# Expert units cut from two tables, with gate weights carried in the rows

**Profiler page.** One profiled execution on the slowest core, in us unless ns is written; L12 is line 12 of the kernel. 1 busy time (PEld: TensorE's weight loads), 2 busy tenths in 40 slices (PEclk: granted clock), 3 DMA queues, 4 the chain that ended last, 5 costly groups with the idle time before them and its releaser, 6 DMA issues.

```text
span 400.7 us, 9428 instructions
## 1 busy us (share of the span) xinstructions
PE 301.0 (75%) x2760; PEld 229.1 (57%) x2761; DVE 312.3 (78%) x884; ACT 219.4 (55%) x370; POOL 187.4 (47%) x234
## 2 busy tenths in 40 slices
PE   3767999898998989888777199998989989820000
PEld 1333675747566575665646188887979979720000
DVE  2899999999999999989956066775767767617995
ACT  1515666483856738576354176675757757520154
POOL 0000035162452606346267037686876878755820
PEclk9868999999999999999989689999999999975555
DMA  7201021120301212001018213222222232109233
GB/s 243 85 18 61 2 67 67 27 94 13 107 26 33 92 33 79 26 21 35 8 42 151 55 54 99 76 81 70 81 82 60 80 84 81 55 6 334 82 99 111
DMA packets 29530, 29.27 MB, mean 73 GB/s; under 512 B 4396, under 2 KB 25133, under 8 KB 29376
## 3 DMA queue, kind: packets, MB, share of 16 engines
q1 hardware_dynamic: 24960, 20.51, 18.2%
q0 software_dynamic: 4544, 8.44, 6.8%
HBM read 17.22 MB, written 12.62 MB: 74 GB/s over the span
## 4 chain that ended last, share of the span: by engine, by line
DVE 45%; PE 33%; issue 9%; DMA 4%; ACT 4%; POOL 3%; SPq 1%; DVEq 0%; POOLq 0%; ACTq 0%
PE ps L550 14%; PE ps L566 13%; DVE inverse L835 7%; DVE relu L1174 3%; DVE state L776 3%; DVE state L804 2%; PE ps L528 2%; DVE state L795 2%; POOL sorted_x L1270 2%; DVE bst L1181 2%; DVE gated L841 1%; DVE both L827 1%; DVE aq L817 1%; DVE diff L780 1%; DMA sorted_x<-rows,slot 1%
## 5 line engine op out<-in xcount | busy, mean ns | idle before, releaser
L1304 POOL DMA_INDIRECT routed_y<-ys,unit_id x78 | 82.6, 1059 | 22.8 <-issue 21.5
L1270 POOL DMA_INDIRECT sorted_x<-rows,slot x64 | 71.2, 1113 | 19.0 <-issue 18.7
L454 PEld LDWEIGHTS ps<-sh_raw,hid 128*128 128x128 f32 x512 | 65.2, 191 | 15.2 <-ACT hid L649 6.2
L454 PE MATMUL ps<-sh_raw,hid 128*128 128x128 f32 x512 | 67.4, 277 | 3.9 <-ACT hid L649 3.9
L1154 DVE TENSOR_SCALAR hid_h<-hid 128x512 f16<-128x512 f32 x78 | 34.1, 437 | 45.2 <-ACT hid L712 45.2
L649 ACT ACTIVATE hid<-ps 128x512 f32<-128x512 f32 x64 | 37.4, 597 | 58.3 <-PE ps L445 58.2
L550 PE MATMUL ps<-x1t,rt_w 128*128 128x256 f16 x468 | 59.1, 277 | 1.7 <-issue 1.2
L566 PE MATMUL ps<-rt_w,hid_h 128*128 x624 | 57.5, 219 | 0.1
L1263 POOL COPY rows<-row_ids 128x4 int32 (+1 forms) x16 | 3.2, 198 | 113.7 <-DVE slot L983 103.1
L1156 DVE SCALAR_TENSOR_TENSOR hid_l<-hid,hid_h 128x512 f16<-128x512 f32 x78 | 54.1, 693 | 2.7
L566 PE MATMUL ps<-rt_w,hid_l 128*128 x312 | 54.4, 219 | 0.0
(11 more groups left out here) (154 smaller groups left out, 485.5 us busy)
## 6 DMA issues: line engine op xcount, KB each, us to landing
xs<-sorted_x SPq DMA_DIRECT2D x39, 129.0 KB
stage<-in_w_rt SPq DMA_DIRECT2D x8, 512.0 KB, 3.4
rt_w<-routed_y SPq DMA_DIRECT2D x8, 512.0 KB, 7.5
xt<-in_xT SPq DMA_DIRECT2D x8, 256.5 KB, 3.1
out<-sh_raw SPq DMA_DIRECT2D x8, 256.0 KB, 2.3
routed_y<-ys,unit_id POOLq DMA_INDIRECT x78, 2.5
sorted_x<-pad SPq DMA_DIRECT2D x9, 129.0 KB, 4.6
sh_raw<-in_w_sh SPq DMA_DIRECT2D x1, 1024.0 KB, 6.0
```

The lines of the kernel that those rows point to most:

```text
L454: mm = nc.tensor.matmul(Y[:, t * C:(t + 1) * C], HID[f % 4][:, t * P:(t + 1) * P], sh_raw[:, 1, f * P:(f + 1) * P], start=(f == 0 and t == ...
L1270: g_.indirect_dma_start(sorted_x, bass.IndirectOffsetOnAxis(ap=slot[c.par][:, k, t:t + 1].bitcast(U32), axis=0), rows[src][:, t, :], None) ...
L1304: g_.indirect_dma_start(routed_y, bass.IndirectOffsetOnAxis(ap=unit_id[u.buf][:, k:k + 1].bitcast(U32), axis=0), ys[u.buf][:, k, :], None, ...
```

**Timings so far.**

| | before |
|---|---|
| median of 3 executions | 402.62 us (402.3 to 402.66) |
| profiled execution | 402.5 us, span 400.7 us |
| PE / DVE / ACT / POOL busy | 301.0 / 312.3 / 219.4 / 187.4 us |
| chain that ended last | DVE 45%, PE 33%, issue 9%, DMA 4%, ACT 4%, POOL 3% |
| 198 to 230 us: PE busy, granted clock | 17.87 of 32.00 us, 0.83 |
| 270 to 310 us: PE busy, granted clock | 36.99 of 40.00 us, 1.00 |
| 360 to 401 us: DVE, POOL, ACT busy | 32.68, 16.24, 11.65 of 41.00 us |

**Reference program.**

```python
x = L0_attn_x                                        # (4, 1024, 128) float32, so 4096 tokens
x = layernorm(x + attention(x))                      # RWKV-like scan over time
raw = x @ centroids.T                                # 8 experts
_, top_idx = top_k(sigmoid(raw + routing_bias), 2)   # two picks for each token
top_w = softmax(take_along_axis(sigmoid(raw), top_idx))
h_sh = gelu(einsum('bsd,nfd->bsnf', x, Wfc_sh))      # 2 shared experts, width 512
shared_out = einsum('bsnf,ndf->bsd', h_sh, Wproj_sh)
h_r = gelu(einsum('bsd,efd->bsef', x, Wfc_r))        # 8 routed experts, width 512
expert_out = einsum('bsef,edf->bsed', h_r, Wproj_r)
routed_out = einsum('bsed,bse->bsd', expert_out, combine)   # combine holds top_w at the two picks
out = layernorm(x + shared_out + routed_out)
```

**Change tried.**

- Rows of the sorted list are 132 float32 words: the split token, then four fields: its first result row, its first expert, the first pick's weight and the difference to the second pick's. One row content serves both picks, so GpSimd writes the fields once and issues the eight scatters of a chunk in a row. ScalarE computes a tanh of the gap of the two scores in each chunk, and VectorE makes two fields of it.
- Two tables: after six chunks one of 17 units, from full blocks of 256 rows that are already there; after all chunks one of the 22 remaining units. The sum stays 39 units. Units 0 to 3 are loaded when six chunks are scattered; TensorE begins units after its work on the last chunk, and asks for the second table at unit 17.
- Units are written out instead of looped. The second layer runs three units behind the turn (it was two), with three buffers of hidden parts. VectorE works out result rows and weights of two units at a time (four small instructions).
- ScalarE applies the weight as it copies results from PSUM: two instructions of 128x128 for each unit instead of one of 128x256.
- At the end GpSimd adds the first pick's results of a chunk to `base` and VectorE the second pick's, in place. The norm is worked out in two groups (chunks 0 to 5, chunks 6 and 7), with VectorE alone; the last tiles are shared between ScalarE and VectorE.

```diff
-ROW = 2 * C + 2
+ROW = C + 4
-RING = 4
-BODY = 2 * RING
+EARLY = 6
+EARLY_UNITS = -(-(TOP_K * EARLY * CH - E * (UT - 1)) // UT)
+GU = [EARLY_UNITS, UNITS - EARLY_UNITS]
+XR = 4
+YR = 4
+HR = 3
+BATCH = 2
+FINAL = ((0, 6), (6, 8))
...
# SyncE
-            sp.wait_ge(pads_out, 16 * (E + 1))
-            for i in range(2):
-                sp.wait_ge(scattered[i], CHUNKS // 2 * TILES * TOP_K * 16)
-            sp.wait_ge(table_ready, 1)
-            for u in FIRST_UNITS:
-                load_unit(u)
-            with sp.Fori(1, PASSES) as g:
-                for j in range(BODY):
-                    load_unit(Unit(g, j))
+            rows_sorted(EARLY, 0)
+            for n in range(XR):
+                load_unit(n)
+            end_pads()
+            for n in range(XR, GU[0]):
+                load_unit(n)
+            rows_sorted(CHUNKS, 1)
+            sp.wait_ge(pads_out, 16 * (1 + E))
+            for n in range(GU[0], UNITS):
+                load_unit(n)
...
# TensorE
-                w = [expert_weights(e, s, 0) for s in range(2)]
-                pe.wait_ge(u_xt, u.n + 1)
+                pe.wait_ge(u_xt, n + 1)
                 for f in range(FC):
...
+                        w = rt_w[:, bass.ds(e, 1), a, f * P:(f + 1) * P].rearrange("p a n -> p (a n)")
+                        mm = nc.tensor.matmul(FCU[n % 2][:, f * UT:(f + 1) * UT], w, ux[n % 2][:, s, :],
                                               start=(f % 2 == 0 and i == 0), stop=(i == 2), skip_group_check=True)
...
+            for n in range(UNITS + 3):
+                g = int(n >= GU[0])
+                if n == GU[0]:
+                    pe.wait_ge(table_ready, 2)
+                    words = expert_words(1)
+                if n < UNITS:
+                    i = n - OFF[g]
+                    e[n] = (words[i // WORD] >> (EXPERT_BITS * (i % WORD))) & (E - 1)
+                    unit_turn(n)
+                if n == 1:
+                    pe.wait_ge(base_done, CHUNKS)
+                if 1 <= n <= UNITS:
+                    unit_fc(n - 1, e[n - 1])
+                if n >= 3:
+                    unit_proj(n - 3, e.pop(n - 3))
...
# ScalarE
-                nc.scalar.activation(ys[u.buf][:, :, :], YU[u.buf % 2], ACT.Copy, scale=1.0 / (SW * SH)).then_inc(u_ys, 1)
+                for k in range(UH):
+                    ins = nc.scalar.activation(ys[n % YR][:, k, :], YU[n % 2][:, k * C:(k + 1) * C], ACT.Copy,
+                                               scale=weight[:, n % MR, k:k + 1])
+                    ins.then_inc(u_ys[k], 1)
...
# VectorE, last chunks and end
             step(LAST1, LAST0, None)
+            early_units()
             step(None, LAST1, None)
...
+                if q is not None:
+                    mix_rows(q)
+                if q is not None and isinstance(q.n, int) and q.n == CHUNKS - 1:
+                    keep_counts(1, CHUNKS)
+                    late_units()
...
                 if q is not None:
                     add_shared(q)
...
+            def add_results(k):
+                dve.wait_ge(yl_in[k], 16)
+                dve.wait_ge(first_added, k + 1)
+                rows_k = base[:, k * TILES:(k + 1) * TILES, :]
+                v.tensor_tensor(rows_k, rows_k, yl[k][:, :, C:2 * C], ALU.add).then_inc(total_done, 1)
...
+            for k in range(*FINAL[0]):
+                add_results(k)
+                final_stats(0, k)
+            final_norm(0, [])
+            for k in range(*FINAL[1]):
+                add_results(k)
+                final_stats(1, k)
+            final_norm(1, [])
+            for k in range(*FINAL[1]):
+                finish(1, k)
...
# GpSimd
-                g_.tensor_tensor(weighted[n % 2][:, :, :], yl[:, tiles, 0:C], mix[:, 0, tiles].unsqueeze(2).to_broadcast([P, TILES, C]),
-                                 ALU.mult).then_inc(weighted_done, 1)
...
-                g_.tensor_tensor(acc[n % 4][:, :, :], weighted[n % 2][:, :, :], base[:, tiles, :], ALU.add).then_inc(acc_done, 1)
+                pool.wait_ge(yl_in[k], 16)
+                g_.tensor_tensor(rows_k, rows_k, yl[k][:, :, 0:C], ALU.add).then_inc(first_added, 1)
```

More of the change, by code:

```diff
@@ L54, in __init__ @@
         self.half, self.par, self.n = half, par, half * 2 + par
[L57 to L73, removed]
 LAST0, LAST1 = (Chunk(CHUNKS // 2 - 1, i) for i in range(2))
+LN = max(b - a for a, b in FINAL) * TILES
 def build(nc, xT, w_att, vecs, w_sh, w_rt, cent, bias, kf, kh, kid, out):
@@ L159, in build @@
         got = sb("got", [P, TOP_K, TILES])
[L160 to L164, removed]
+        gap = sb("gap", [P, TILES])
+        tanh = sb("tanh", [P, TILES])
         slot_e = sb("slot_e", [P, TILES * E])
@@ L178, in build @@
-        past_c = sb("past_c", [P, UNITS, E])
+        room = sb("room", [P, E])
+        done = sb("done", [P, E + 1])
+        done_row = sb("done_row", [P, 1])
+        skip = sb("skip", [P, E])
+        past = sb("past", [P, max(GU), E])
+        past_r = sb("past_r", [P, max(GU), E])
         unit_e = sb("unit_e", [P, UNITS])
[L180 to L183, removed]
+        unit_p = sb("unit_p", [P, max(GU)])
@@ L184, in build @@
+        unit_q = sb("unit_q", [P, max(GU)])
         unit_row = sb("unit_row", [P, UNITS], I32)
[L185 to L209, removed]
+        unit_w = sb("unit_w", [P, WORDS * WORD])
+        code2 = sb("code2", [P, WORDS * WORD // 2])
@@ new lines, in build @@
+        code4 = sb("code4", [P, WORDS * WORD // 4])
+        codes = [sb(f"codes{g}", [P, WORDS], I32) for g in range(2)]
+        pad = sb("pad", [P, UH, ROW])
+        xs = sb("xs", [P, XR, UH, ROW])
+        xs_h = xs.rearrange("p r k c -> p (r k c)").bitcast(F16).rearrange("p (r k c) -> p r k c", k=UH, c=2 * ROW)
+        second = sb("second", [P, MR, UH])
+        unit_id = sb("unit_id", [P, MR, UH], I32)
+        unit_z = sb("unit_z", [P, MR, UH])
+        weight = sb("weight", [P, MR, UH])
@@ new lines, in build @@
+        ys = [sb(f"ys{i}", [P, UH, C]) for i in range(YR)]
+        waiter = sb("waiter", [P, 2], I32)
+        zeros = sb("zeros", [P, 2], I32)
+        hid = sb("hid", [P, 4, CH])
+        ux = [sb(f"ux{i}", [P, 2, UT], F16) for i in range(2)]
+        uhid = [hid[:, i * 2:(i + 1) * 2, :].rearrange("p a n -> p (a n)") for i in range(2)]
+        hid_h = [sb(f"hid_h{i}", [P, FC * UT], F16) for i in range(HR)]
+        hid_l = [sb(f"hid_l{i}", [P, FC * UT], F16) for i in range(HR)]
+        late = rt_w.rearrange("p e s n -> p (e s n)").bitcast(F32).rearrange("p (k t d) -> p k t d", t=TILES, d=TOP_K * C)
@@ L211, in build @@
+        yl = [late[:, k, :, :] for k in range(CHUNKS)]
         ps = ctx.enter_context(nc.psum_tensor("ps", [P, 8, 512], F32))
         K, V, R, ATT = (ps[:, i, :] for i in range(4))
-        HID = [hid[i // 2][:, i % 2 * CH:(i % 2 + 1) * CH] for i in range(4)]
+        HID = [hid[:, i, :] for i in range(4)]
         TR = ps[:, 4, :].bitcast(F16).rearrange("p (s n) -> p s n", s=2)
@@ L292, in build @@
         base_done = sem("base_done")
+        counted_done = sem("counted_done")
         table = sem("table")
         ends_ready = sem("ends_ready")
+        first_added = sem("first_added")
         table_ready = sem("table_ready")
-        xs_in = [sem(f"xs_in{i}") for i in range(RING)]
+        xs_in = [sem(f"xs_in{i}") for i in range(XR)]
+        u_meta = sem("u_meta")
+        u_step = sem("u_step")
         u_ids = sem("u_ids")
@@ L359, in _ @@
                 load_chunk(Chunk(h, 1))
[L362 to L375, removed]
@@ L392, in _, with end_pads @@
[L392 to L402, removed]
+            def end_pads():
+                sp.wait_ge(ends_ready, 1)
+                ends = nc.values_load_multi_w_load_instructions(end_row[0:1, 0:E], engines=[mybir.EngineType.SP],
+                                                                min_val=0, max_val=DUMP)[1]
+                for r in ends:
+                    sp.dma_start(sorted_x[bass.ds(r, UT), :].rearrange("(k p) c -> p k c", p=P), pad[:, :, :]).then_inc(pads_out, 16)
@@ new lines, in rows_sorted, with load_unit @@
+            def rows_sorted(chunks, g):
+                for i in range(2):
+                    sp.wait_ge(scattered[i], chunks // 2 * TILES * TOP_K * 16)
+                sp.wait_ge(table_ready, g + 1)
+            def load_unit(n):
+                r = sp.value_load(unit_row[0:1, n:n + 1], min_val=0, max_val=DUMP)
+                if n >= XR:
+                    sp.wait_ge(u_turned, n - XR + 1)
+                    sp.wait_ge(u_meta, (n - XR) // BATCH + 1)
+                    sp.wait_ge(u_ids, (n - XR) // BATCH + 1)
+                sp.dma_start(xs[:, n % XR, :, :], sorted_x[bass.ds(r, UT), :].rearrange("(k p) c -> p k c", p=P)).then_inc(xs_in[n % XR], 16)
@@ new lines, in _ @@
+            rows_sorted(EARLY, 0)
[8 more added lines that the diff above has]
+                load_unit(n)
+            for i in range(YR):
+                sp.wait_ge(y_out[i], len(range(i, UNITS, YR)) * 16 * UH)
```

(180 more changed lines are left out.)

456 lines of the change are left out of this document (151 added, 305 removed).

**Estimate beforehand.** The prediction took TensorE as the limit in the units, at 2.87 us a unit. Savings at seam, units and end gave 402.6 - 5 - 8 - 6 = 383.6, stated as 383 us, range 372 to 396.

**After the run.** The kernel now needs 4.2% less time.

The changed kernel takes 385.4 us (median of 4 executions, 384.49 to 386.28) against 402.46 us before: ratio 0.9577, 95% interval 0.9548 to 0.9607. The forecast was 383 us.

The account below looks back on a forecast made before the run.

Parts of the forecast that it names:

- The seam: Between chunks and units: TensorE's wait for the first unit's rows goes, some time comes back; net 5 us saved.
- wait of 9.74 us: Before the units: TensorE waits until 228.04 for the first unit's rows; claimed to go with six chunks' rows at hand.
- The fields and gates: VectorE's added work in each of seven chunks, about 0.3 us a chunk, a cost of 2 us.
- The first table: Some 18 dependent small VectorE instructions ahead of the last routing, costing about 1.4 us more than VectorE idles there.
- The second table and the wait for tanh: Both stand before the last base, which the first product was said to wait for; a cost of about 1 us.
- The units: Unit loop written out: some 2 us for each of four passes goes, 8 us saved; 2.87 us a unit stays.
- ScalarE was put at 2.6 us a unit: In the units: ScalarE grows from 2.2 to about 2.6 us a unit, GpSimd to about the same, both under 2.87.
- The end: Last stretch: one GpSimd instruction a chunk instead of two, one VectorE instruction instead of four; net 6 us saved.
- results that leave GpSimd later: At the end: the last results leave GpSimd about 1 us later, a cost counted against the saving there.
- The late group norm: At the end: the norm of six chunks comes late, and ScalarE then has 24 tiles at 0.4 us.
- The strongest way to slower: In the units: 20 more dynamic slices each take a TensorE sequencer slot, 0.7 us a unit, 29 us, giving 412 us.

**Why the prediction was right.**

**What made the kernel faster.** Three causes, each tested by a run. The largest is that TensorE no longer waits for the last scatter before it begins the units: with all unit loads held back until every row had landed, and nothing else undone, the changed kernel took 394.3 us instead of 385.4, 8.9 more. At the end each engine makes fewer passes over a chunk's results: with one idle GpSimd pass for each chunk added, the changed kernel took 392.5 us, 7.1 more, and its last stretch was as long as before (33.7 us from the first instruction on the results to the last tile, against 26.1). And the units are written out: with TensorE's loop alone written out, the kernel before took 396.7 us instead of 402.5, 5.8 less. These sum to 21.8 us, and 17.1 were measured, because the change also costs time. It issues the last scatter 8.8 us later than before (228.54 against 219.78), so the 8.9 us of the early start are won against a start that the change itself had made later: with the loads held back, the first product came 5.9 us later than in the kernel before. Two more of its costs were measured: the first table stood ahead of the last chunk's logits (moved behind them, 383.3 us, 2.1 less), and unit 4 waited for a buffer (with six buffers, 380.8 us, 4.6 less).

**The seam, forecast as 5 us net, measured as 4.5.** The net was right and its parts were not; that they cancelled is luck. Forecast was a wait of 9.74 us gone, less 2 us for VectorE's fields and gates in seven chunks, 1.4 for the first table, and 1 for the second table and the wait for tanh.

The fields and gates: the last chunk's copy for routing began 0.86 us later (201.29 to 202.15). That is less than the traces differ among themselves: in four runs with the same code up to this copy it began between 201.37 and 202.88. The first table: VectorE began it at 201.99 and took the logits at 205.97 instead of 202.89, 3.1 us later in all and 2.2 beyond the 0.86. The second table and the wait for tanh cost nothing here: the table's last instruction ends at 222.52, and the last shared product at 222.59 is what the base at 222.63 waits for. The first product did not wait for that base either, as was forecast: the base ended at 223.32, and the product at 225.33 waited for ScalarE's copy of the turned rows.

Two terms were missing. TensorE stood for 3.0 us before the last chunk's ranks were counted, and the shared products behind that pause were slow (1.62 us at 209.61 and 1.63 us at 212.31, for groups that took 1.14 and 1.05 us before); the granted clock from 209 to 214 us was 0.66, and 1.00 in the kernel before. That made the stretch up to the base 1.7 us longer. With 0.4 us regained between logits and ranks, this and the 3.1 us above make up the base's delay of 4.3 us. And 1.3 us of issue stood before the first turn.

**The units, forecast as 8 us, measured as 6.8.** The unit of 2.87 us stayed and the loop's edges went, as forecast; from the fifth unit's first layer to the last one's it is 98.6 us (238.15 to 336.72) against 107.05 (241.74 to 348.79), 8.5 less. With TensorE's loop alone written out it is 101.0 (241.75 to 342.73), so 6.1 of the 8.5 are TensorE's loop; no run takes the other 2.4 apart. What the sum lacked are the two ends of the stretch, 0.9 and 0.8 us longer. At the first, the load of unit 4 waits until VectorE has read unit 0's and 1's fields (229.74), though TensorE had turned both by 224.51; TensorE stands for 1.74 us, and its next two groups take 2.26 and 2.21 us instead of 1.31 and 1.34. The first units run on an empty pipe with only the first layer to do, in about 1.5 us each, so four buffers that are enough at 2.87 us a unit are not enough there. With six the kernel gave back 4.6 us. At the other end the second layer runs three units behind instead of two, and the last copy comes 5.99 us after the last first layer begins, where it was 5.22. ScalarE was put at 2.6 us a unit; it is 2.37 (92.3 us of copies and Gelus over 39 units), and GpSimd is 2.76 with its issue (107.5 over 39). TensorE stays the limit.

**The end, forecast as 6 us net, measured as 6.5.** It is 7.8 from the first addition on, less 1.5 for results that leave GpSimd later (1 was forecast), and 0.2 of landing. The last three units' results are copied 1.34 us apart, while GpSimd needs 2.6 us for a unit's two scatters: its last six begin at 340.69 and the last is issued at 347.11.

The chain of waits through the additions is VectorE's in both kernels (in the changed one from 356.64 on). Before, its four additions of a chunk took up to 3.99 us beside GpSimd and 1.12 alone. Now its one addition takes 0.68 us alone and 0.84 to 1.67 beside GpSimd, and GpSimd's takes 1.25 us alone and 1.60 on average beside VectorE's; a chunk takes 1.67 us, in which both are busy almost throughout. With two GpSimd passes a chunk takes 2.67 us and VectorE's addition 1.44. So the single GpSimd pass is needed for the gain. What VectorE's merged addition or the norm in two groups would give by themselves no run shows; with two GpSimd passes the end was as long as before in spite of both.

The four statistics instructions with one input in SBUF take 0.87 us beside GpSimd and alone; the addition has two. By the Trainium skill, SBUF — State Buffer, "Who interferes with whom", a VectorE instruction with two SBUF inputs contends with a GpSimd instruction that reads SBUF, and one with a single SBUF input outside the 2-port modes does not: the trace agrees with both. Not every instruction with one input came out unharmed: in the run with the added pass a TENSOR_SCALAR of the norm took 1.24 us beside GpSimd, 0.17 in the changed kernel; in which mode it ran no trace shows. The late group norm costs what was said: ScalarE then has its 24 tiles and three more in 10.49 us, and ends the kernel.

**The strongest way to slower, 412 us by TensorE's sequencer.** The forecast called the sequencer nearly full and priced twenty more dynamic slices a unit at 0.7 us, if each took a slot. It did not come: with the slices in place a unit takes 2.87 us as before, and the groups of 12 and 24 products 1.31 and 1.34 us. The traces give no sign that the sequencer set the pace of a unit.

**What to carry to other kernels.**

When a phase waits for the last item of the one before, ask how much of it needs only the earlier items; a wait of 9.7 us went that way. But what is put on the last item's path to make it possible is paid as far as it does not fit into a gap (here a table of 4 us in a gap of 1.7, with a gap of 7.7 us a little later). Count buffers for the first turns of a pipeline, not for its steady pace: a ring that suffices at 2.87 us a unit stopped TensorE at 1.5, and the stop cost its clock as well. A buffer is free only when its last reader is done, and here that was VectorE with four small fields, 5 us behind TensorE. Where two engines slow each other, a pass taken off one can shorten the other's chain: one more GpSimd pass a chunk cost 7.1 us, though GpSimd has only 1% of the chain that ends last. Adding an idle pass tests this. And do not add up the worths of parts that were each undone alone: 8.9, 7.1 and 5.8 us stood against 17.1 measured.

**What the runs showed of the hardware.**

- A stop of 1.74 us in TensorE's work, at a granted clock of 1.00, was followed by two groups that took 4.5 us instead of 2.65 (2.26 and 2.21 us for groups of 1.31 and 1.34). The granted clock was 0.50 from 235.0 to 236.5 us, the lower of its two levels (1.2 and 2.4 GHz), 0.72 in the window from 234 to 240, and 1.00 again from 237.5 on. Without the stop, with six buffers, it was 1.00 throughout that window.
- Pauses of TensorE before the same products of the last chunk: after 3.0 us the granted clock was 0.66 (209 to 214 us of the changed kernel), after 1.2 us it was 1.00 (206 to 212 us of the kernel before).
- A pass of TensorE's loop began with 0.57 us of issue the first time and 1.27 to 1.48 us the other three, and 1.19 us stood behind the last. Reading the experts' words without the loop left 0.39 us over a plain unit.
- One GpSimd pass more a chunk lengthened VectorE's additions from 0.84 to 1.44 us, and two small ones of the norm (128x24 elements) from 0.19 and 0.17 to 1.07 and 1.24 us.
- A tanh between two Gelus loads no table, while the first Gelu after an Exp is preceded by a table load of 1.28 us. Timeline of the changed kernel, ScalarE's rows in the last chunk:

```profile
206.54 1.28 ACT L633 ACT_TABLE_LOAD   x1
...
217.71 0.60 ACT L633 ACTIVATE hid<-ps 128x512 f32<-128x512 f32 x1 [0.94 <-PE ps L429]
218.20 0.20 ACT L622 ACTIVATE tanh<-gap 128x4 f32<-128x4 f32 x1
...
219.24 0.60 ACT L633 ACTIVATE hid<-ps 128x512 f32<-128x512 f32 x1 [0.85 <-PE ps L429]
```
